# Map rows of a tile in one transfer, second-pass spectrum one image ahead, final pass without a loop

**Profile.** The page is one execution under the profiler, slowest core; times in us unless marked ns, Lnnn a source line. Parts: engine busy times, 40 slices in busy tenths (PEclk is TensorE's granted clock), DMA queues, the critical chain, the costliest instruction groups (busy, mean ns, idle before and its releaser), DMA issues. The chain is left out here.

```text
span 4023.4 us, 77883 instructions
## 1 busy us (share of the span) xinstructions
PE 3002.5 (75%) x26018; PEld 1495.1 (37%) x26018; DVE 2748.0 (68%) x2969; ACT 2141.8 (53%) x2940; POOL 1513.6 (38%) x876
## 2 busy tenths in 40 slices
PE   6988898989446767677715877877777778877776
PEld 3555555555211222222203434344333344443332
DVE  1888888888865355555444767677777677777766
ACT  6777676767200011111014767677776677776665
POOL 0110101010111111111113766666666666666666
PEclk9988888988668888888857999999999999999999
DMA  9878777677269999999915989899999899999898
GB/s 373 287 256 282 260 265 274 244 285 253 76 259 354 325 341 376 362 361 374 334 53 183 337 313 329 313 325 321 313 315 320 306 330 334 329 334 311 311 314 288
DMA packets 280512, 1199.08 MB, mean 298 GB/s; under 512 B 35145, under 2 KB 37038, under 8 KB 197934
## 3 DMA queue, kind: packets, MB, share of 16 engines
q1 hardware_dynamic: 266126, 1152.07, 79.9%
q0 software_dynamic: 14112, 43.37, 3.4%
HBM read 883.53 MB, written 311.73 MB: 297 GB/s over the span
## 5 line engine op out<-in xcount | busy, mean ns | idle before, releaser
L1323 POOL TENSOR_TENSOR c_ot<-c_ot,c_pp 128x1024 f32<-128x1024 f32 x512 | 1211.8, 2368 | 727.0 <-DVE c_ot L1272 651.8
L1262 DVE SCALAR_TENSOR_TENSOR c_xt<-c_xt,keep_k,c_p_u 128x1024 f32<-128x1024 f32 x512 | 654.0, 1277 | 332.5 <-DMA c_xt<-in_x 170.8
L1118 PE MATMUL c_p_u<-c_mv,c_zc 64*128 64x256 f32 x4096 | 612.3, 420 | 225.1 <-DVE c_xt L1262 163.1
L1272 DVE SCALAR_TENSOR_TENSOR c_ot<-c_p_f,keep_k,c_xt 128x1024 f32<-128x1024 f32 x512 | 657.3, 1284 | 177.0 <-DMA out<-c_ot 134.4
L1198 ACT ACTIVATE c_pp<-c_p_p,c_cols 128x1024 f32<-128x1024 f32 x512 | 570.5, 1114 | 362.4 <-PE c_p_p L1132 359.0
L1205 ACT ACTIVATE c_sq<-c_xt,c_cols 128x1024 f32<-128x1024 f32 x512 | 584.2, 1141 | 139.5 <-DVE c_xt L1262 138.8
L1118 PEld LDWEIGHTS c_p_u<-c_mv,c_zc 64*128 64x128 f32 x4096 | 371.4, 195 | 532.9 <-DVE c_xt L1262 321.3
L327 ACT ACTIVATE a_junk<-a_xt 128x1024 bf16<-128x1024 f32 x512 | 537.2, 1053 | 28.8 <-DMA a_xt<-in_x 21.5
L246 PE MATMUL a_p_rows<-a_xt,a_dft_h 128*64 128x512 f32 x2048 | 517.5, 652 | 33.6 <-DMA a_bias_t<-in_bias 19.5
L1132 PE MATMUL c_p_f<-c_rt,c_lwc 64*128 64x512 bf16 x1024 | 328.0, 402 | 179.6 <-DVE c_ot L1272 161.3
L663 PE MATMUL b_p_al<-b_xt,b_awc 128*32 128x512 f32 x2048 | 312.4, 682 | 161.2 <-DMA b_xt<-in_x 116.3
(11 more groups left out here) (209 smaller groups left out, 3029.8 us busy)
## 6 DMA issues: line engine op xcount, KB each, us to landing
a_xt<-in_x SPq DMA_DIRECT2D x256, 1024.0 KB, 8.0
b_xt<-in_x SPq DMA_DIRECT2D x128, 2048.0 KB, 16.0
c_xt<-in_x SPq DMA_DIRECT2D x256, 1024.0 KB, 16.7
out<-c_ot SPq DMA_DIRECT2D x256, 1024.0 KB, 18.4
maps<-b_maps POOLq DMA_DIRECT2D x64, 192.0 KB, 5.7
dmap<-b_dmap POOLq DMA_DIRECT2D x16, 768.0 KB, 11.6
c_rt<-maps SPq DMA_DIRECT2D x512, 24.0 KB
c_dmap<-dmap SPq DMA_DIRECT2D x16, 768.0 KB, 17.2
```

Source lines behind the costliest of these rows:

```text
L1118: last = nc.tensor.matmul(p_u[:, 512 * at + W * r:512 * at + W * r + W], zc[t // CH][64 * at:64 * at + 64, i], mv[t % NB][64 * at:64 * at ...
L1262: V.scalar_tensor_tensor(out=u, in0=u, scalar=kc, in1=p_u[:], op0=ALU.mult, op1=ALU.add).then_inc(u_done, 1)
L1272: V.scalar_tensor_tensor(out=ot[t % NB][:, at], in0=p_f[:], scalar=kinv, in1=xt[t % NB][:, at], op0=ALU.add, op1=ALU.mult).then_inc(f_done, 1)
L1323: P.tensor_tensor(o, o, pp[n][:], ALU.add).then_inc(o_done, 1)
```

**Timings so far.**

- time, median of 3: 3998.57 us (3991.98 to 4014.85)
- time of the profiled execution: 4024.94 us
- its span: 4023.4 us
- busy: PE, DVE, ACT, POOL: 75%, 68%, 53%, 38%
- DMA: 1199.08 MB, mean 298 GB/s
- pass B, main part: about 1100 to 2090 us
- pass C: 2110 us to the end

**Computes.**

```python
# layer 0: spectral convolution on 32 x 17 low modes, 4 heads of 16 channels
def _L0_conv_ref(x, weight_re, weight_im, bias):
    x_freq = jnp.fft.rfft2(x, axes=(-2, -1))
    xf = x_freq.reshape(B, n_heads, head_in, fH, fW)
    core = jnp.einsum('bhixy,hioxy->bhoxy', xf[:, :, :, :m_x, :m_y], weight[:, :, :, :m_x, :m_y])
    ...
    return jnp.fft.irfft2(out_freq, s=(H, W), axes=(-2, -1)) + bias

# layer 1: hyperbolic batch normalisation over the 64 channels of each pixel
def _L1_conv_ref(x, gamma, beta):
    m = jnp.mean(xf, axis=0)
    mu = m / jnp.sqrt(jnp.maximum(m[0] * m[0] - jnp.sum(m[1:] * m[1:]), EPS))
    alpha = jnp.maximum(xf[:, 0] * mu[0] - xf[:, 1:] @ mu[1:], 1.0 + EPS)
    d = jnp.arccosh(alpha)
    var = jnp.mean(d * d)
    v = (d / jnp.sqrt(alpha * alpha - 1.0))[:, None] * (xf - alpha[:, None] * mu[None, :])
    vo = v - (v[:, 0] / (1.0 + mu[0]))[:, None] * mu_plus_o[None, :]
    s = gamma[None, :] * vo[:, 1:] / (jnp.sqrt(var) + EPS) + beta[None, :]
    t = jnp.sqrt(1.0 + jnp.sum(s * s, axis=1, keepdims=True))
    ...

x = x + _L0_conv_ref(_gn(x), ...)   # _gn: 32 groups of 2 channels
x = x + _L1_conv_ref(_gn(x), ...)
```

**Change tried.** The maps get 24 rows in DRAM instead of 12, with the repeats that pass C wants, so that one transfer puts all rows of a tile on partitions 4, 9, 14 and so on. Pass B writes the repeats by 12 more transfers an image, issued by ScalarE. Its spectrum load no longer follows the wait for the last image's contraction, since the weights that this wait protected are double-buffered and copied by VectorE. Pass C has all 16 images written out, with constant waits, and reads its per-image weights and columns where they lie instead of from copies.

```diff
 # pass B
-    maps_v = io["maps"].rearrange("b m s (k j n) -> b j (s k) m n", j=4, n=512)
+    maps_v = io["maps"].rearrange("b (q g s) (k j n) -> b g j (s k) q n", q=6, g=2, j=4, n=512)
...
             def entry(b, par):
-                pe.wait_ge(w_ready, b + 1)
+                pe.wait_ge(w_ready[par], b + 2 - par)
...
+            def repeat_maps(b):
+                act.wait_ge(maps_ready, b + 1)
+                for j in range(4):
+                    at = slice(32 * j, 32 * j + 32)
+                    for a in (0, 3):
+                        act.dma_start(maps_v[b, 1, j, :, a:a + 2], maps[at, a:a + 2]).then_inc(again_out, 16)
+                    act.dma_start(maps_v[b, 1, j, :, 2::3], maps[at, 0::3]).then_inc(again_out, 16)
...
             # gpsimd
-            def weights(b):
-                if not is_at(b, 0):
-                    pool.wait_ge(al_mm, b * T)
-                P.tensor_copy(awc[:, :, 15:47:16], aw[:, b]).then_inc(w_ready, 1)
...
-                    pool.dma_start(maps_v[b, j], maps[at]).then_inc(maps_out, 16)
+                    pool.dma_start(maps_v[b, 0, j], maps[at]).then_inc(maps_out, 16)
...
             def entry(b):
-                weights(b)
                 load_modes(b)
                 store_urows(b - 1)
                 load_dense(b)
                 store_dense(b - 1)
...
             # vector
+            def weights(b, par):
+                V.tensor_copy(awc[:, par, :, 15:47:16], aw[:, b] if isinstance(b, int) else aw[:, bass.ds(b, 1)].squeeze(1)).then_inc(w_ready[par], 2)
...
                 combine(b)
                 dense(b - 1, 1)
+                weights(b + 1, 1)
                 combine(b + 1)
                 dense(b, 0)
+                weights(b + 2, 0)

 # pass C
-    maps_v = io["maps"].rearrange("b m s (t n) -> b t (m s) n", n=TC)
+    maps_v = io["maps"].rearrange("b r (t n) -> b t r n", n=TC)
...
                 r, m = rt[t % NB], mv[t % NB]
+                sp.dma_start(r[MAP_AT:MAP_AT + 24 * MAP_STEP:MAP_STEP], maps_v[b, t]).then_inc(r_in[t % NB], 16)
                 for at in range(2):
-                    for row, rows in ((0, 6), (6, 4), (10, 2)):
-                        sp.dma_start(r[64 * at + row:64 * at + row + rows], maps_v[b, t, 6 * at:6 * at + rows]).then_inc(r_in[t % NB], 16)
                     sp.dma_start(m[64 * at + M2:64 * at + M2 + 2].rearrange("p (n r) -> p n r", n=2), bmap_v[b, t, at]).then_inc(r_in[t % NB], 16)
...
-            entry(0)
-            with sp.Fori(1, B - 1) as b:
-                entry(b)
-            entry(B - 1, last=True)
+            for b in range(B):
+                entry(b, last=b == B - 1)
...
             # and so on every other engine; on scalar also
-                S.activation(pp[n][:], p_p[:], ACT.Identity, bias=cols[:, 1:2]).then_inc(pp_done, 1)
+                S.activation(pp[n][:], p_p[:], ACT.Identity, bias=keep["cols"][:, b, 1:2]).then_inc(pp_done, 1)
...
-            def weights(b):
-                S.activation(lwc[:], keep["lw"][:, b].rearrange("p c s -> p (c s)"), ACT.Copy).then_inc(w_ready, 1)
-
-            def columns(b):
-                if not is_at(b, 0):
-                    act.wait_ge(pp_done, b * GR)
-                    act.wait_ge(sq_done, b * GR)
-                    S.activation(idle[:], idle[:], ACT.Copy).then_inc(cols_free, 1)
-                S.activation(cols[:], keep["cols"][:, b], ACT.Copy).then_inc(cols_ready, 1)
```

More of the change, by code:

```diff
@@ L34 @@
 EPS = 1e-5
+MAP_AT, MAP_STEP = 4, 5
+MAP_PAIRS = ((0, 2, 4), (1, 3), (5,))
 def constants():
@@ L70, in constants @@
     scale = np.where(ky == 0, 1.0, 2.0)[:, None] / N
-    iw = np.zeros((YS, W))
+    iw = np.zeros((48, W))
     iw[:KY], iw[KY:M2] = scale * np.cos(w), -scale * np.sin(w)
@@ L83, in constants @@
     m[:, 10] = np.where(p // 2 == 0, 1.0, -1.0)
[L84 to L87, removed]
+    for a, at in enumerate((12, 18)):
+        for part, pairs in enumerate(MAP_PAIRS):
+            for pair in pairs:
+                for s in range(2):
+                    m[MAP_AT + MAP_STEP * (12 * a + 2 * pair + s), at + 2 * part + s] = 1.0
     c["misc"] = m
@@ L566, in stage_b @@
     dense_v = lambda a: a.rearrange("b s (k j n) -> b j (s k) n", j=4, n=512)
-    maps_v = io["maps"].rearrange("b m s (k j n) -> b j (s k) m n", j=4, n=512)
+    maps_v = io["maps"].rearrange("b (q g s) (k j n) -> b g j (s k) q n", q=6, g=2, j=4, n=512)
     x_in = [sem(f"x_in{k}") for k in range(NX)]
-    c_in, setup, w_ready = sem("c_in"), sem("setup"), sem("w_ready")
+    c_in, setup, w_ready = sem("c_in"), sem("setup"), [sem(f"w_ready{k}") for k in range(2)]
     pow_done, mean_ready = sem("pow_done"), sem("mean_ready")
@@ L576, in stage_b @@
     e_ready, maps_ready, maps_out, beta_out, dmap_out = sem("e_ready"), sem("maps_ready"), sem("maps_out"), sem("beta_out"), sem("dmap_out")
+    again_out = sem("again_out")
     var_in, var_mm, std_ready = sem("var_in"), sem("var_mm"), sem("std_ready")
@@ L595, in stage_b @@
         arow, lrow = sb("arow", [128, B, C]), sb("lrow", [128, B, C])
-        aw, awc = sb("aw", [128, B, 2, 2]), sb("awc", [128, 2, 47])
+        aw, awc = sb("aw", [128, B + 2, 2, 2]), sb("awc", [128, 2, 2, 47])
         ac, lc, q2, q3, dsum = sb("ac", [128, B]), sb("lc", [128, B]), sb("q2", [128, B]), sb("q3", [128, B]), sb("dsum", [128, B])
@@ L635, in _ @@
             sp.dma_start(idft_h[0:64], cst["idft_d"]).then_inc(c_in, 16)
-            sp.dma_start(idft_w[:], cst["idft_w"]).then_inc(c_in, 16)
+            sp.dma_start(idft_w[:], cst["idft_w"][0:YS]).then_inc(c_in, 16)
             sp.dma_start(ones[:], cst["sel"][:, 0]).then_inc(c_in, 16)
@@ L662, in contract @@
                             at = 2048 * half + 512 * j
-                            last = nc.tensor.matmul(out[32 * j:32 * j + 32, :], awc[:, kind, 15 - k:47 - k], xt[t % NX][:, at:at + 512],
+                            last = nc.tensor.matmul(out[32 * j:32 * j + 32, :], awc[:, par, kind, 15 - k:47 - k], xt[t % NX][:, at:at + 512],
                                                     start=(k == 0), stop=False, skip_group_check=True)
@@ L733, in entry @@
                 distances(b)
+                repeat_maps(b)
             act.wait_ge(setup, 4)
@@ L738, in _ @@
                 entry(b)
+            act.wait_ge(again_out, B * 192)
         @block.gpsimd
@@ L786, in _ @@
             P.memset(minus1[:], -1.0).then_inc(setup, 1)
+            load_modes(0)
             pool.wait_ge(setup, 4)
@@ L790, in _ @@
             pool.wait_ge(aw_ready, 4)
-            weights(0)
-            load_modes(0)
+            for b in range(2):
+                P.tensor_copy(awc[:, b, :, 15:47:16], aw[:, b]).then_inc(w_ready[b], 2)
             load_dense(0)
@@ L838, in dense @@
                     dve.wait_ge(maps_out, b * 64)
+                    dve.wait_ge(again_out, b * 192)
                 V.tensor_scalar(al[:], p_al[par][:], col(ac, b), 1.0 + EPS, ALU.add, ALU.max).then_inc(al_read, 1)
@@ L891, in _ @@
             ch.inc(V.memset(awc[:], 0.0))
+            ch.inc(V.memset(aw[:, B:B + 2], 0.0))
             ch.inc(V.memset(uw[:], 0.0))
@@ L910, in _ @@
                 mask = misc[:, 8 + s:9 + s].to_broadcast((128, B))
-                V.scalar_tensor_tensor(out=aw[:, :, 0, s], in0=rcol[:], scalar=mcol[:], in1=mask, op0=ALU.mult, op1=ALU.mult).then_inc(aw_ready, 1)
-                V.scalar_tensor_tensor(out=aw[:, :, 1, s], in0=keep["cols"][:, :, 0], scalar=gb[:, 1:2], in1=mask, op0=ALU.mult, op1=ALU.mult).then_inc(aw_ready, 1)
+                V.scalar_tensor_tensor(out=aw[:, 0:B, 0, s], in0=rcol[:], scalar=mcol[:], in1=mask, op0=ALU.mult, op1=ALU.mult).then_inc(aw_ready, 1)
+                V.scalar_tensor_tensor(out=aw[:, 0:B, 1, s], in0=keep["cols"][:, :, 0], scalar=gb[:, 1:2], in1=mask, op0=ALU.mult, op1=ALU.mult).then_inc(aw_ready, 1)
             ch.inc(V.tensor_scalar(s1(4), mrow[:, 0:1], 1.0, None, ALU.add))
@@ L945, in _ @@
             dense(0, 0)
+            dve.wait_ge(aw_ready, 4)
+            weights(2, 0)
             with dve.Fori(2, B - 1, 2) as b:
@@ L983, in stage_c @@
     c_in, zeroed, filled = sem("c_in"), sem("zeroed"), sem("filled")
-    z_mm, z_sb, w_ready = sem("z_mm"), sem("z_sb"), sem("w_ready")
+    z_mm, z_sb = sem("z_mm"), sem("z_sb")
     u_mm, f_mm, t_mm = sem("u_mm"), sem("f_mm"), sem("t_mm")
     u_done, f_done, sq_done, pp_done, o_done = sem("u_done"), sem("f_done"), sem("sq_done"), sem("pp_done"), sem("o_done")
-    dn_in, t_read, chain, cols_ready = sem("dn_in"), sem("t_read"), sem("chain"), sem("cols_ready")
-    cols_free = sem("cols_free")
+    dn_in, t_read, chain = sem("dn_in"), sem("t_read"), sem("chain")
     arg_ready, th_ready, o0_ready, o0_out = sem("arg_ready"), sem("th_ready"), sem("o0_ready"), sem("o0_out")
@@ L1001, in stage_c @@
         sq = [sb(f"sq{k}", [128, TC]) for k in range(2)]
-        lwc = sb("lwc", [128, 2 * C], BF16)
-        cols, idle = sb("cols", [128, 2]), sb("idle", [128, 1])
         dmap = sb("dmap", [128, 3, 512])
```

(31 more changed lines are left out.)

**Outcome.** New time over old: 0.918, so faster.

The kernel after takes 3671.95 us (median of 4, 3668.91 to 3678.57) against 3999.96 us for the kernel before in the same comparison: a ratio of 0.918, with an interval of 0.915 to 0.921. That is 328 us less. Its profiled span is 3667.9 us, 355.5 us under the span before. The profiled execution of the kernel before, at 4024.94 us, was 25 us slower than its median, so differences between the two traces add up to 355 us and not to 328.

A forecast was written before the change was run, and what follows sets the result against it. The prediction took SyncE's queue to pace pass C, with DMA bandwidth the next limit, and TensorE's waits to cost pass B. From 3998.57 us it subtracted 135 for pass C and 25 for pass B: about 3840 us, range 3750 to 3930.

The forecast's parts named there:

- SyncE's own queue paces the loop images: Pass C: chain of waits almost wholly this queue's issues, 11.9% a transfer; with five of ten gone, DMA bandwidth takes over.
- that possibility: Pass C: long issues are only backpressure of full DMA queues; 322 GB/s stays, about 4030 us; slower by over 0.5%: 0.05.
- image 0 shows what a written-out pass reaches: Pass C: image 0, already written out, shows the change's worth: 376 and 359 GB/s against 322 in the loop images.
- the 350 GB/s that the sum took from it: Pass C: rate estimated between three measured rows, cutting an image from about 117 to 108 us.
- The term for pass C, 135 us: Pass C: 9 us less an image over 15 images, about 135 us.
- the DMA share of 0.93: Pass C loop stretch: DMA already 93% busy, so the full five issues a tile were not counted as gain.
- A net gain of 25 us in pass B: Pass B: most TensorE waits removed, about 115 us over the pass, limited by bandwidth and repeats; net 25 us.
- Both waits that the prediction named: Pass B: TensorE loses 49.0 us to the combined spectrum and 29.2 us to its weights within some ten images.
- their 38 us of bytes: Pass B: the repeats add 12.6 MB, 38 us at 331 GB/s.

**Why the prediction was wrong.**

The prediction said 3840 us, within 3750 to 3930, and it came to 3672 us: 328 us faster where 160 were forecast.

**The main cause of the gain, which the prediction missed.** In pass C the map rows of a tile came by transfers of 6, 4 and 2 rows. The rows of such a transfer go to only a few of the sixteen DMA engines, and these few set the pace of the large transfers, which need every engine. One transfer of 24 rows spreads them over twelve. Put alone into the kernel before, with its loops kept, it shortened pass C from 1842 to 1624 us. Cut again into six transfers of four rows in the kernel after, it lengthened pass C from 1573 to 1901 us. That the shape does this at an equal number of transfers is shown by two kernels that brought the same 24 rows by two transfers: 12 and 12 rows took 3686.7 us, 17 and 7 rows 4641.9 us, with the mean DMA share down from 0.98 to 0.71 and stretches in which the rate fell to 25 to 49 GB/s. The number of transfers has a part of its own: one more of 12 rows cost 14 us of pass C, and five more of 1 KB each, spread over all engines, cost 133 us. So if such costs add up, 195 us or more of the 328 us of six transfers of four rows go to the shape. The page DMA: Bandwidth & Descriptors of the Trainium skill (Why a DMA increments its semaphore by 16 and not by 1) states the rule: a transfer runs on the largest number of engines up to 16 that divides the outer size, and on a SyncE queue these are the lowest-numbered ones. By it 17 or 37 rows go to one engine, 24 or 12 rows to twelve; the runs agree, with a DMA share of 0.07 while a constant of 37 rows was loaded at the start of pass C, one engine in sixteen, and with the count of small packets, which fell by four a tile with 17 and 7 rows (one and seven engines for twelve) and rose by twelve with 12 and 12. The trace doesn't show the engines one by one: that they are the same ones each time is the page's statement, which the sizes below bear out.

A count by that page's rule, an estimate, shows how close this is. The first engine gets, for each tile, 64 KB of input, 64 KB of output and 8 KB of the other map, and of the map rows 24 KB before, 8 KB after, 24 KB in six transfers of four rows, and 72 KB when they were cut 17 and 7. Over the measured 7.2, 6.1, 7.4 and 9.9 us a tile (pass C by 256) that is 22.8, 24.0, 22.1 and 21.5 GB/s, near one value, beside the 22 GB/s that DMA moved during the load of 37 rows.

**That SyncE's own queue paces the loop images, by ten issues a tile and its register waits: wrong as the main cause.** In the 60 us that the prediction read, the chain of waits did run through the queue's issues. Over 1550 us of the same pass the output transfers had the largest share, 20.6%, and the issues of the map loads 16.9%. And when all images were written out and the six transfers kept, the time was 4019 us and pass C 1850 us: most of the issue time left the chain, the output transfers took its place, and the pace stayed. The step that failed is reading a chain of back-to-back issues as their cost. At least part of it was the queue being slowed by late transfers: the same three issues took 0.9 us at the start of pass C and up to 1.9 us later, and with 17 and 7 rows only two map issues a tile filled 45.5% of the chain, against 0.9% with 12 and 12. The prediction named that possibility, and concluded from it that the pass would then stay at 322 GB/s. That was the second error: such backpressure came from a few engines, and spreading the rows raised the rate. Five issues fewer a tile do have some worth, up to the 133 us that five transfers of 1 KB cost.

**That image 0 shows what a written-out pass reaches: wrong.** With every image written out, image 0 was as quick as before (384 GB/s over 40 us of it) and the later ones still moved 317 GB/s. Why image 0 is quicker stays open. So the 350 GB/s that the sum took from it had no ground; pass C reached 372 GB/s, and an image got 16.8 us shorter (269.4 by 16) where 9 us were forecast. The term for pass C, 135 us, measured 269 us.

**Taking the DMA share of 0.93 as a sign that little more could be had: wrong.** The share is a mean over sixteen engines, and it can't tell full ones from idle ones. It went from 0.93 to 0.98 with 16% more bytes a second. Idle engines alone would move share and rate by the same factor; here a byte also kept an engine busy 9% less time (0.98 by 372 against 0.93 by 322), and why stays open. The clock of TensorE, 0.96 in both windows, had no part.

**The loop's real worth.** With the map rows spread, writing the pass out, and reading weights and columns in place, brought pass C from 1624 to 1573 us, 51 us. With the six transfers kept, writing the pass out alone gained nothing (1850 us for 1842); that the overloaded engines hid it is the likely reason, and not shown.

**A term that the prediction put at nothing, by passing over a line of the change.** A constant is loaded over 48 partitions instead of 37 at the start of pass C. Its eight loads held the queue for 43.9 us before and 3.8 us after; alone this edit gave 44 us (3948.98 against 3993.12 us). With 37 rows the DMA share was 0.07, one engine in sixteen.

**A net gain of 25 us in pass B: about right in size, for a reason only half seen.** Pass B ended 24 us earlier on average of the traces with either code (41 us between the two main ones), with 386 GB/s for 350 between 1300 and 1950 us. Both waits that the prediction named are gone from that stretch, 73.4 us for the combined spectrum and 39.6 us for the weights in 12 images. A third took their place: TensorE waits 160.8 us for ScalarE's copy of the spectrum, where it waited 31.7 us. The price of the repeats was not their 38 us of bytes. With the spectrum still loaded late, the repeats alone made pass B 178 us longer, and the trace shows ScalarE's twelve stores ahead of the spectrum copy, for which TensorE waited 23 us an image. The early spectrum load and the double-buffered weights together make the repeats affordable: with both pass B took 778.5 us, without either 984.2 us. Which of the two does it wasn't tried.

**What to carry to other kernels.**

Look at the outer size of every transfer, small ones above all: a few KB with 2, 4, 6 or 17 rows can hold back megabytes that are spread evenly, and a load of 48 rows can hold its queue for a tenth of the time of one of 37. A DMA share of 0.93 with transfers outstanding meant here, at least in part, uneven engines and not a full path; compare the rate with the best stretch of the same kernel. A queue whose issues fill the chain of waits may itself be held up by late engines. When a single edit shows no change, split the trace by pass before calling it worthless: here one load a tile gave 218 us and 178 us were lost elsewhere.

**What was not expected.**

- 37 rows of the constant moved at 22 GB/s with a DMA share of 0.07; 48 rows took 3.8 us of the queue for 43.9.
- 17 and 7 rows instead of 12 and 12 for 96 KB a tile cost 955 us in 256 tiles, 3.7 us a tile.
- Five transfers of 1 KB a tile, which nothing needs for its result, cost 133 us in pass C, 0.10 us for each, with the DMA share at 0.98.
- Two map issues a tile filled 45.5% of the chain of waits with 17 and 7 rows, and 0.9% with 12 and 12.
